# Mask, x1 addition and layer-norm root at other places in the order of VectorE and GpSimd of a graph-attention kernel

**Profile.** The page is one execution under the profiler, slowest core; times in us unless marked ns, Lnnn a source line. Parts: engine busy times, 40 slices in busy tenths (PEclk is TensorE's granted clock), DMA queues, the critical chain, the costliest instruction groups (busy, mean ns, idle before and its releaser), DMA issues.

```text
span 2548.2 us, 48209 instructions
## 1 busy us (share of the span) xinstructions
PE 2404.0 (94%) x16007; PEld 1704.5 (67%) x16104; DVE 2016.9 (79%) x7192; ACT 2027.4 (80%) x4202; POOL 1693.1 (66%) x1617
## 2 busy tenths in 40 slices
PE   2699999999999999999999999999999999999962
PEld 2466767776677776777677776777767776777641
DVE  3777798788887888788887888878887888878753
ACT  2587788888878888888888889788887888888763
POOL 2355686667866677666866678666776668766662
PEclk9899999999999999999999999999999999999985
DMA  5111231112211132112311223111321122112111
GB/s 167 46 26 20 48 83 26 38 39 75 74 23 39 42 80 63 30 39 58 76 34 38 45 75 69 22 38 45 76 63 30 38 59 75 37 36 46 47 33 38
DMA packets 299273, 129.89 MB, mean 51 GB/s; under 512 B 210960, under 2 KB 297744, under 8 KB 299024
## 3 DMA queue, kind: packets, MB, share of 16 engines
q1 hardware_dynamic: 299024, 126.81, 20.9%
HBM read 59.66 MB, written 16.78 MB: 30 GB/s over the span
## 4 chain that ended last, share of the span: by engine, by line
PE 82%; DVE 6%; ACT 5%; POOL 4%; issue 2%; SPq 1%; DMA 1%; another core or an unknown queue 0%; POOLq 0%; DVEq 0%; ACTq 0%
PE psY L473 35%; PE psH L459 30%; PE psG L438 6%; PE psG L459 4%; PE psT L432 2%; PE psT L425 2%; PE psT L533 1%; PE psG L533 1%; ACT hl L573 1%; PE psH L409 1%; ACT psH L595 1%; POOL rb L980 1%; POOL xs L961 1%; POOL x L966 1%; ACT rr L573 1%
## 5 line engine op out<-in xcount | busy, mean ns | idle before, releaser
L473 PE MATMUL psY<-w2h,ghi 128*128 128x256 f16 x3072 | 837.4, 273 | 5.0 <-DVE rr L725 3.2
L473 PE MATMUL psY<-w2h,glo 128*128 128x256 f16 x3072 | 837.4, 273 | 0.0
L473 PE MATMUL psY<-w2l,ghi 128*128 128x256 f16 x3072 | 837.4, 273 | 0.0
L595 ACT ACTIVATE ghi<-psH,b1col 128x512 f16<-128x512 f32 x672 | 464.4, 691 | 310.5 <-PE psH L459 309.0
L715 DVE TENSOR_TENSOR glo<-psH,ghi 128x512 f16<-128x512 f32 x672 | 458.3, 683 | 255.8 <-ACT psH L595 255.5
L459 PE MATMUL psH<-hth,w1h 128*128 128x512 f16 x1344 | 509.8, 379 | 9.3 <-DMA htl<-nhl 5.8
L459 PE MATMUL psH<-htl,w1h 128*128 128x512 f16 x1344 | 509.9, 379 | 0.0
L459 PE MATMUL psH<-hth,w1l 128*128 128x512 f16 x1344 | 509.9, 379 | 0.0
L595 ACT ACTIVATE psH<-psH,b1col 128x512 f32<-128x512 f32 x672 | 445.6, 663 | 0.0
L473 PEld LDWEIGHTS psY<-w2h,ghi 128*128 128x128 f16 x3072 | 300.5, 98 | 100.5 <-DVE glo L715 6.6
L473 PEld LDWEIGHTS psY<-w2l,ghi 128*128 128x128 f16 x3072 | 300.6, 98 | 94.4
(11 more groups left out here) (107 smaller groups left out, 4716.2 us busy)
## 6 DMA issues: line engine op xcount, KB each, us to landing
xin<-in_x_dram SPq DMA_DIRECT2D x32, 512.0 KB, 3.7
x<-in_x_dram SPq DMA_DIRECT2D x32, 512.0 KB, 5.0
out_dram<-ob SPq DMA_DIRECT2D x32, 512.0 KB, 2.9
adjin<-in_adj_dram SPq DMA_DIRECT2D x32, 256.0 KB, 3.9
adj<-in_adj_dram SPq DMA_DIRECT2D x32, 256.0 KB, 3.2
glo<-in_L_gnn_W_dram SPq DMA_DIRECT2D x3, 1024.0 KB, 5.0
ghi<-in_L_gnn_W_dram SPq DMA_DIRECT2D x3, 1024.0 KB, 5.0
hth<-nhl SPq DMA_TRANSPOSE x96, 3.2
```

The lines of the kernel that those rows point to most:

```text
L473: last = pe.matmul(psY[b // 2][:, b % 2 * D:(b % 2 + 1) * D], g[:, c, b * P:(b + 1) * P], w[:, l, c, :], start=(c == 0 and n == 0 and b % ...
L595: last = act.activation(dst, bank[:], ACT.Gelu, bias=b1col[:, layer(k), m:m + 1], scale=1.0 / WSCALE)
```

**Old kernel.**

| what | value |
|---|---|
| time, median of 3 | 2549.99 us (2549.23 to 2550.35) |
| profiled execution: time, span | 2550.35 us, 2548.2 us |
| TensorE matmul busy | 2404.0 us, 94% |
| VectorE busy | 2016.9 us, 79% |
| ScalarE busy | 2027.4 us, 80% |
| GpSimd busy | 1693.1 us, 66% |
| mean granted TensorE clock | 0.981 of full speed |
| share of the chain that ended last | PE 82%, DVE 6%, ACT 5%, POOL 4% |

**Reference program.**

```python
def block0(x, adj):                      # x: 128 x 128 x 256
    mask = adj + eye(n) > 0
    for l in range(3):
        scores = leaky((x @ w[l, :d])[:, :, None] + (x @ w[l, d:])[:, None, :] + b[l])
        attn = softmax(where(mask, scores, -inf))
        h = layernorm(x + attn @ x, g1[l], beta1[l])
        x = layernorm(h + gelu(h @ W1[l] + b1[l]) @ W2[l] + b2[l], g2[l], beta2[l])
    return x
def block1(x, adj):
    h = x @ W.T
    e = leaky(h @ a1 + (h @ a2).T)
    return elu(softmax(where(adj == 0, -1e9, e)) @ x)
x = x + block0(relu(norm(x)), adj)
x = x + block1(relu(norm(x)), adj)
```

**Change tried.** Four edits of order, in two engines. On VectorE the mask of layer 0 goes from step 0 to step 1 of the window, behind the scores and maximum of the second block (where the window has them) and the first GELU subtraction (`gelu_parts(it, k, 0)`). On GpSimd the addition of the layer-2 result into x1 goes from the start of window k+2 to the end of window k+1, right behind the multiply by gamma that makes the result; with it goes its wait for the mask. The inverse root of the layer norm of the kernel's input (`mv0`) goes ahead of that multiply. No instruction is added or removed.

```diff
@@ -788,14 +788,14 @@
                     if step == 0 and has(it, k + 2):
                         score_half(it, k + 2, 0, q - (phase <= 1))
                         score_half(it, k + 2, 1, q - (phase <= 1))
-                    if step == 0 and has(it, k + 2) and layer(k + 2) == 0:
+                    if step == 0 and l1 and phase == 2:
+                        dve.wait_ge(l_kink, group(it, q, 1, 1))
+                        scores_and_max(lrl, lv, lnmax).then_inc(l_max, 1)
+                    if step == 1 and has(it, k + 2) and layer(k + 2) == 0:
                         g = (k + 2) // PER * SLOTS + (k + 2) % PER
                         dve.wait_ge(adj_in, group(it, g, 16, 16))
                         dve.tensor_tensor(mask0[g % SLOTS][:], adjin[:], neg_eye[:].rearrange("p (a j) -> p a j", a=1)
                                           .broadcast_to((P, GB, P)), ALU.is_le).then_inc(mask0_ok, 1)
-                    if step == 0 and l1 and phase == 2:
-                        dve.wait_ge(l_kink, group(it, q, 1, 1))
-                        scores_and_max(lrl, lv, lnmax).then_inc(l_max, 1)
                     if step == 1 and has(it, k + 1):
                         for b in range(GB):
                             if b % 2 == 0:
@@ -937,13 +937,6 @@
                     apart(pool)
                     pool.tensor_scalar(kcol[:], scol[(k + 2) % SLOTS][:, GB:2 * GB], abk[:, layer(k + 2), 0:1], None,
                                        ALU.add).then_inc(kcol_ok, 1)
-                if has(it, k - 2) and layer(k - 2) == L - 1:
-                    s = (k - 2) % SLOTS
-                    if has(it, k + 2):
-                        pool.wait_ge(mask0_ok, group(it, (k + 2) // PER * SLOTS + (k + 2) % PER, 1, 1))
-                    pool.wait_ge(x_ok, stage(it, k - 2, 2, 1))
-                    pool.wait_ge(x1_ok, group(it, (k - 2) // PER * SLOTS + s, 1, 1))
-                    pool.tensor_tensor(x1[s][:], x1[s][:], rr[:], ALU.add).then_inc(x_ok, 1)
                 if has(it, k + 1):
                     pool.wait_ge(probs, stage(it, k + 1, 1, 1))
                     apart(pool)
@@ -989,17 +982,22 @@
                 if l1 and phase == 0:
                     pool.wait_ge(l_stats, group(it, q, 2, 2))
                     inverse_std(mv3, ln3, l_small, lambda j: group(it, q, 4, j))
-                if has(it, k - 1):
-                    l, s = layer(k - 1), (k - 1) % SLOTS
-                    pool.wait_ge(n2_ok, stage(it, k - 1, 1, 1))
-                    pool.tensor_tensor(rr[:] if l == L - 1 else xs[s][:], rr[:],
-                                       rows[:, l, 2:3, :].broadcast_to((P, GB, D)), ALU.mult).then_inc(x_ok, 1)
                 if has(it, k + 4) and layer(k + 4) == 0:
                     g = (k + 4) // PER * SLOTS + (k + 4) % PER
                     pool.wait_ge(p_stats, group(it, g, 2, 2))
                     if not isinstance(it, int) or it * SLOTS + g >= 1:
                         pool.wait_ge(relu_ok, group(it, g, 1, 0))
                     inverse_std(mv0, ln0, p_small, lambda j: group(it, g, 4, j))
+                if has(it, k - 1):
+                    l, s = layer(k - 1), (k - 1) % SLOTS
+                    pool.wait_ge(n2_ok, stage(it, k - 1, 1, 1))
+                    pool.tensor_tensor(rr[:] if l == L - 1 else xs[s][:], rr[:],
+                                       rows[:, l, 2:3, :].broadcast_to((P, GB, D)), ALU.mult).then_inc(x_ok, 1)
+                    if l == L - 1:
+                        pool.wait_ge(x_ok, stage(it, k - 1, 2, 1))
+                        g = (k - 1) // PER * SLOTS + s
+                        pool.wait_ge(x1_ok, group(it, g, 1, 1))
+                        pool.tensor_tensor(x1[s][:], x1[s][:], rr[:], ALU.add).then_inc(x_ok, 1)
 
             walk(pool, window)
```

**Forecast.** The prediction took TensorE to bound the kernel, with next to nothing to win. Window costs of 8 us an iteration made 56 us over seven, cut by perhaps a fifth to 45: 2595 us, range 2560 to 2620.

**Outcome.** Slower: a run takes 2.3% more time than it did.

The changed kernel takes 2607.76 us (median; 2606.63 to 2608.85) against 2549.72 us of the kernel before, measured beside it: 58 us more, a ratio of 1.0227 with a 95% interval of 1.0209 to 1.0245.

A forecast was written before the change was run, and what follows sets the result against it.

The forecast's parts named there:

- The step that the overlap holds VectorE: Layer-0 scores, second window: multiply and addition run amid eight score operations and hold VectorE some 4 us.
- the window that it had read: Second of four windows per iteration, multiply at 356.12 to 358.47 in the old trace; forecast to cost 3 us.
- The step that the lateness reaches TensorE: Second window: mask ends near 366 instead of 361.8, while TensorE wants it at 363.76; that window costs 3 us.
- the residual 3 us late: Second window: the residual, for which TensorE already waited 0.37 us, comes some 3 us later.
- the sum: Four windows at 3, 2, 2.5 and 0.5 us: 8 us an iteration, 56 us over seven, taken as 45.
- TensorE's own lateness: Over the seven iterations, claimed to hide perhaps a fifth of the 56 us, leaving 45.
- The strongest other way: GpSimd's addition waits out or slips between scores, within TensorE's slack: 2549 us, at best 2545; same 0.13, faster 0.05.

**Why the prediction was right, and where its sum was off.**

**The main cause.** The change lets two wide GpSimd operations (128x1024, 2.35 us each, the multiply that ends layer 2 and the addition into x1) run while VectorE computes the score columns of the next layer-0 stage; that falls into four windows of each of seven iterations. A score operation that meets one of them stands until it is over and so takes up to 2.56 us instead of 0.41. In the changed kernel the score operations took 79.6 us more than before, TensorE came to wait 43.7 us for the mask and the columns behind them, and the time rose by 58 us to 2607.8 us. With both wide operations replaced by small ones of nearly the same length, at the same place in the order, the kernel took 2548.7 us against 2549.3 of the kernel before: the whole loss is that of the overlap with these two operations. With only the addition replaced it took 2555.5 us.

**The step that the overlap holds VectorE.** The prediction read it from one score operation of the kernel before, which took 1.03 us beside the old multiply, and expected 4 us of hold in the second window of an iteration. Right: in the window that it had read, two operations of 2.56 us held VectorE 4.3 us, 3.7 more than before; the multiply and addition ran from 359.4 to 364.4, expected from 358.3 to 363; the mask ended at 366.9, expected near 366. One thing was taken for general that was not: in the kernel before only this one window, in the first of the seven iterations, had a held score operation, so the 0.6 us that VectorE had lost to the old multiply was lost once. The Trainium skill, page "SBUF — State Buffer", section "Who interferes with whom", says that a VectorE instruction with two SBUF inputs contends with a GpSimd instruction that reads SBUF, and that the loser fully blocks; the trace agrees, as the held score operations end 0.27 and 0.28 us behind the wide GpSimd operation. It also says that one with at most one SBUF input (outside the two-port modes) does not contend. That fits the second score step, which reads one input from PSUM: in the kernel before it took 0.29 us at 342.28, in the middle of a GpSimd addition of 2.36 us that began at 341.77.

**The step that the lateness reaches TensorE.** Right in kind: in the window that was read TensorE waited 2.26 us for the mask, and that window cost 2.5 us, expected 3. The prediction also expected the residual 3 us late as a second wait. It isn't one: TensorE's wait for it went only from 2.6 us to 3.5 us in total, since TensorE, already late by the mask, comes to it later too.

**The step that was off: the sum.** The second window was put at 3 us, its neighbours at 2 and 2.5, the fourth at 0.5: 8 us an iteration, 56 us over seven. That was cut by a fifth to 45 us because TensorE's own lateness would hide some of it. The loss was 58 us. Measured at TensorE's score rows, which already contain whatever its lateness hides, the four windows cost 3.1, 1.7, 2.6 and 0.5 us in the last two iterations, where the clock stays full: 7.8 us an iteration, so there was nothing to cut. That the uncut 8 us were so near is partly luck, as the first window was put 1.1 us too low and the second, outside the first iteration, 1.3 us too high. And a term was missing, TensorE's clock. In six of the 28 windows the granted clock fell during or just behind a wait of 2.2 to 2.9 us, and matmuls of 512 columns took 0.63 us instead of 0.38; that came to 9.0 us of TensorE's time. The four iterations behind the first, which hold five of the six falls, cost 9.0 to 10.3 us each.

**The parts.** They don't add up. The addition moved alone cost 13.9 us, the inverse root moved alone 11.1 us, the mask moved alone 2.3 us (ratio 1.0008, interval 0.9999 to 1.0017, so hardly told from nothing), the sum 27 us; all together cost 58. Alone, each part holds VectorE for 1.1 to 1.5 us a window, and most of that is slack; the two GpSimd moves together hold it 2.9 us, and 1.8 of it is paid. The mask's place costs some 9 us once these two are there (2598.1 us with the mask put back, 2607.8 with it moved), partly because TensorE's longest waits then reach 2.9 us and the clock falls, which it never does with the mask put back (between 150 and 2440 us).

**The strongest other way** was that GpSimd's addition would slip between the scores without holding them, for 2549 us. It did not: exactly one score operation ran between multiply and addition, and then VectorE was held again. That GpSimd is merely late is excluded as well: in the window that was read it waited 1.54 us for VectorE before its next operation, and filling nearly the same time with small operations cost nothing.

**What stays open.** Making the two wide operations wait until scores and mask were done removed TensorE's wait for its score rows, but took 2643.3 us, as kcol came late behind them, and 2595.7 us with kcol ahead of them, as the addition then held the second block's scores and the residual. So late wide operations cost as well. In the kernel of 2595.7 us TensorE waits some 22 us longer for the residual, 12 for the GELU subtraction and 6 to 7 for the attention weights; which of these goes back to which hold was not resolved. The small operations that took the place of the wide ones were powers instead of a multiply and an addition, so their width and their kind changed together, and no run changed the width alone. For the width speaks one row of the kernel before: there a multiply of 128x4, in an inverse root, ran at 360.07 us beside score operations of 0.41 and 0.42 us. Why the clock fell at some waits and not at others as long is open too.

**What to carry to other kernels.**

An idle-looking place on an engine is not free if its operation takes something from a busier engine: before moving a wide GpSimd operation, look at which VectorE operations will run beside it and whether both their inputs lie in SBUF, and find one such pair in the trace already there (here 1.03 us against 0.41). Count the lateness against the slack of the window in which it falls, not of the kernel: two moves that cost 11 and 14 us alone cost 49 together. A wait that keeps two engines apart helps only where nothing that others need stands behind it in the same queue: here such a wait removed the 43.7 us before TensorE's score rows, and the kernel still took 2643.3 us.

**What the runs showed of the hardware.**

- A GpSimd operation does not hold VectorE by its time alone: powers of 128x4 of 1.0 to 1.1 us each ran beside score operations of 0.41 us, an addition of 128x1024 (2.42 us) held one for 2.15 us. The hold is whole: between two wide operations 0.07 us apart one score operation runs, then VectorE stands again.
- Small GpSimd operations can be slowed, too: the last step of an inverse root took 0.52 us beside the scores, 0.24 us in the root before it.
- A TensorE wait can cost more than its length, but need not. After 2.26 us of waiting the granted clock was 0.68 of full speed on average over 4 us; six matmuls that start 0.22 us apart at the 2.4 GHz level started up to 0.43 us apart at the 1.2 GHz level, some 1.2 us more. Two waits of 2.9 us left the clock full.
